# Layer norms worked off by chunk, cross-attention scores one group ahead, expert list before the matches

### What does this kernel compute?

```python
def _layernorm(x, axis=-1, eps=1e-05):
    m = jnp.mean(x, axis=axis, keepdims=True)
    v = jnp.var(x, axis=axis, keepdims=True)
    return (x - m) / jnp.sqrt(v + eps)

x = x + _L0_attn_ref(_layernorm(x, axis=-1), ...)
x = x + _L0_xattn_ref(_layernorm(x, axis=-1), ctx_1024, ...)   # softmax attention, 16 heads of 16
x = x + _L0_ffn_ref(_layernorm(x, axis=-1), ...)
...
x = x + _L3_ffn_ref(_layernorm(x, axis=-1), ...)   # top 2 of 8 experts, then a layer norm with gamma and beta
```

### What does the change do?

Norms: the second half of the pairs is added on POOL; the variance, the root, the reciprocal, the spread and the scaling go chunk by chunk, with their sums in the chunk's own PSUM bank; a one-element Sqrt runs on ACT ahead of the squares. In cross-attention the pairs on POOL and the squares' sums stand around the clearing of v, one key unit moves behind the norm's PE work, and the scores lead by one group instead of two in L0_xattn and L3_xattn (no mask, with an output projection); there the queries, the spread of the sums and DVE's row sums move with them. In the routed mixture the list of experts comes ahead of the weights and matches, the 32 lane comparisons become four, and in L3_ffn the first six bias products come ahead of or between the slot products. Cut to its core (`Norm` is changed as `layernorm` is):

```diff
 class Norm:
+    def later_pairs(self, pool):
+        for c in range(NCH // 2, NCH):
+            self.add_pair(self.nc.gpsimd, c).then_inc(self.later_pair_done.sem, 1)
...
-        mm.then_inc(self.var_done.sem, 1)          # variances: once, after all chunks
+    def variance(self, pe, c):
+        pe.wait_ge(self.centre_done.sem, self.centre_done.at(c + 1))
+        pe.wait_ge(self.pair_square_done.sem, self.pair_square_done.at(c + 1))
+        for t in range(self.CT):
+            mm = self.nc.tensor.matmul(self.core.psum[:, c, t:t + 1], self.pair_square[:, c, t * P:(t + 1) * P],
+                                       self.core.mean_w[:, 0:1], start=True, stop=True)
+        mm.then_inc(self.var_done.sem, 1)
+    def spread_scale(self, pe, c):
+        pe.wait_ge(self.rstd_done.sem, self.rstd_done.at(c + 1))
...
+    def scales(self, pe):
+        self.variance(pe, 0)
+        for c in range(1, NCH):
+            self.variance(pe, c)
+            self.spread_scale(pe, c - 1)
+        self.spread_scale(pe, NCH - 1)
     def squares(self, act):
+        self.nc.scalar.activation(self.table[:], self.core.eps[:], ACT.Sqrt)
         for c in range(NCH):
             ... Square of chunk c
+            if c >= 2:
+                deviation(c - 2)
+        deviation(NCH - 2)
+        deviation(NCH - 1)
     def centre(self, dve):
-        for c in range(NCH):
+        for c in range(NCH // 2):
             ... pair of chunk c
     def scale(self, dve):
+        invert(0)
         for c in range(NCH):
+            if c + 1 < NCH:
+                invert(c + 1)
             ... scale chunk c
 def cross_attention
+        AHEAD = 2 if mask is not None or not project else 1
...
+                norm.later_pairs(pool)
                 nc.gpsimd.memset(v_sb[:], 0.0).then_inc(v_zeroed.sem, 1)
+                norm.pair_squares(pool)
...
-                for u in range(EARLY):
+                for u in range(EARLY - 1):
                     kv_unit(u)
-                norm.variances(pe)
-                kv_unit(EARLY)
-                norm.spreads(pe)
+                norm.scales(pe)
+                for u in range(EARLY - 1, EARLY + 1):
+                    kv_unit(u)
...
-                    if g + 2 < NG:
-                        scores(g + 2)
+                    if g + AHEAD < NG:
+                        scores(g + AHEAD)
...
-                    sum_rows(g)
-                    if g + 2 < NG:
-                        prepare_scores(g + 2)
+                    if AHEAD == 2:
+                        sum_rows(g)
+                    if g + AHEAD < NG:
+                        prepare_scores(g + AHEAD)
                     if blk == 0 and n >= 1:
                         normalise(n - 1)
+                    if AHEAD == 1:
+                        sum_rows(g)
 def routed_mixture
-                    for c in range(K2):
-                        ins = nc.vector.tensor_scalar(lane[:, c, :], iota_lane, part[:, 1, c:c + 1], None, ALU.is_equal)
+                    for q in range(4):
+                        c = slice(q * 8, q * 8 + 8)
+                        nc.vector.tensor_tensor(lane[:, c, :], ..., ALU.is_equal).then_inc(lane_matched.sem, 1)
...
                 place_tiles()
+                find_experts()
                 weigh()
                 place_tokens()
                 split_weights()
                 match()
-                find_experts()
                 list_slots()
```

More of the change, by code:

```diff
@@ L183, in layernorm @@
         gb = st.buf("gamma_beta", [P, 2, KT])
+        table = st.buf("sqrt_table", [P, 1])
+        later_pair_done = st.count("later_pair_done")
         pair_done, pair_square_done = st.count("pair_done"), st.count("pair_square_done")
@@ L210, in _, with variance @@
             def _(pe):
-                for c in range(NCH):
[L212 to L215, removed]
+                def variance(c):
                     pe.wait_ge(pair_square_done.sem, pair_square_done.at(c + 1))
@@ L220, in _, with spread_scale @@
                     mm.then_inc(var_done.sem, 1)
-                for c in range(NCH):
+                def spread_scale(c):
                     pe.wait_ge(centre_done.sem, centre_done.at(c + 1))
@@ L227, in _, with deviation @@
                     mm.then_inc(spread.sem, 1)
+                for c in range(NCH):
+                    if c < NCH // 2:
+                        pe.wait_ge(pair_done.sem, pair_done.at(c + 1))
+                    else:
+                        pe.wait_ge(later_pair_done.sem, later_pair_done.at(c - NCH // 2 + 1))
+                    nc.tensor.matmul(ps[:, MEAN + c, :], core.mean_w[:], pair[:, c, :],
+                                     start=True, stop=True).then_inc(mean_done.sem, 1)
+                variance(0)
+                for c in range(1, NCH):
+                    variance(c)
+                    spread_scale(c - 1)
+                spread_scale(NCH - 1)
             @block.scalar
             def _(act):
+                def deviation(c):
+                    act.wait_ge(var_done.sem, var_done.at(c + 1))
+                    nc.scalar.activation(std[:, c], ps[:, VAR + c, 0:CT], ACT.Sqrt,
+                                         bias=core.eps[:, 0:1]).then_inc(std_done.sem, 1)
+                nc.scalar.activation(table[:], core.eps[:], ACT.Sqrt)
                 for c in range(NCH):
@@ L245, in _ @@
             def _(pool):
+                for c in range(NCH // 2, NCH):
+                    nc.gpsimd.tensor_tensor(pair[:, c], src[:, 0, tokens(c)], src[:, 1, tokens(c)],
+                                            ALU.add).then_inc(later_pair_done.sem, 1)
                 for c in range(NCH):
@@ L267, in _, with invert @@
                     dve.wait_ge(loaded.sem, loaded.at(32))
-                for c in range(NCH):
+                def invert(c):
                     dve.wait_ge(std_done.sem, std_done.at(c + 1))
                     nc.vector.reciprocal(rstd[:, c], std[:, c]).then_inc(rstd_done.sem, 1)
+                invert(0)
                 for c in range(NCH):
+                    if c + 1 < NCH:
+                        invert(c + 1)
                     dve.wait_ge(spread.sem, spread.at(c + 1))
@@ L288 @@
 class Norm:
+    CT = CH // P
     def __init__(self, st, src, dst, square=None, pairs=None):
@@ L295, in __init__ @@
         self.pair, self.pair_square = both[:, 0], both[:, 1]
-        self.std = st.buf("std", [P, T // P])
-        self.rstd = st.buf("rstd", [P, T // P])
-        self.pair_done, self.mean_done, self.centre_done = st.count("pair_done"), st.count("mean_done"), st.count("centre_done")
+        self.std = st.buf("std", [P, NCH, self.CT])
+        self.rstd = st.buf("rstd", [P, NCH, self.CT])
+        self.table = st.buf("sqrt_table", [P, 1])
+        self.pair_done, self.later_pair_done = st.count("pair_done"), st.count("later_pair_done")
+        self.mean_done, self.centre_done = st.count("mean_done"), st.count("centre_done")
         self.square_done, self.pair_square_done = st.count("square_done"), st.count("pair_square_done")
@@ L304, in tokens, with add_pair @@
         return slice(c * CH, (c + 1) * CH)
+    def add_pair(self, engine, c):
+        return engine.tensor_tensor(self.pair[:, c], self.src[:, 0, self.tokens(c)], self.src[:, 1, self.tokens(c)], ALU.add)
+    def later_pairs(self, pool):
+        for c in range(NCH // 2, NCH):
+            self.add_pair(self.nc.gpsimd, c).then_inc(self.later_pair_done.sem, 1)
     def means(self, pe):
         for c in range(NCH):
-            pe.wait_ge(self.pair_done.sem, self.pair_done.at(c + 1))
+            if c < NCH // 2:
+                pe.wait_ge(self.pair_done.sem, self.pair_done.at(c + 1))
+            else:
+                pe.wait_ge(self.later_pair_done.sem, self.later_pair_done.at(c - NCH // 2 + 1))
@@ L309, in means @@
             self.nc.tensor.matmul(self.core.psum[:, c, :], self.core.mean_w[:], self.pair[:, c, :],
                                   start=True, stop=True).then_inc(self.mean_done.sem, 1)
[L312 to L318, removed]
-        mm.then_inc(self.var_done.sem, 1)
@@ L321, in spreads @@
[L321 to L329, removed]
@@ L331, in squares @@
-    def squares(self, act):
+    def variance(self, pe, c):
[4 more added lines that the diff above has]
+                                       self.core.mean_w[:, 0:1], start=True, stop=True)
+        mm.then_inc(self.var_done.sem, 1)
+    def spread_scale(self, pe, c):
+        pe.wait_ge(self.rstd_done.sem, self.rstd_done.at(c + 1))
+        for t in range(self.CT):
+            mm = self.nc.tensor.transpose(self.core.psum[:, c, t * P:(t + 1) * P],
+                                          self.rstd[:, c, t:t + 1].to_broadcast([P, P]), self.core.ident[:])
+        mm.then_inc(self.spread.sem, 1)
@@ new lines, in scales, with deviation @@
+    def scales(self, pe):
+        self.variance(pe, 0)
+        for c in range(1, NCH):
+            self.variance(pe, c)
+            self.spread_scale(pe, c - 1)
```

(64 more changed lines are left out.)

12 lines of the change are left out of this document (5 added, 7 removed).

### What does the profiler show before the change?

How to read it: one execution, slowest core, us unless ns; L and a number is a source line. 1 busy time by engine, 2 the same in 40 slices (tenths; PEclk the granted TensorE clock), 3 DMA queues, 4 the chain that set the end, 5 groups by cost and what they waited for, 6 DMA issues and landing times. The chain is left out here.

```text
span 2545.2 us, 45482 instructions
## 1 busy us (share of the span) xinstructions
PE 2218.1 (87%) x18648; PEld 1630.2 (64%) x18648; DVE 1304.7 (51%) x1719; ACT 1001.4 (39%) x1745; POOL 508.9 (20%) x356
## 2 busy tenths in 40 slices
PE   5899988989887989968988599997899898799994
PEld 3566656667565653333465599995666665699993
DVE  3455536866685852247787422223677586411115
ACT  2566655630353544521165111211565464333331
POOL 1322311020232320001100122221344200222221
PEclk7899999999998999978998799997999999799996
DMA  6999970010000010005102466664000003455542
GB/s 203 317 319 329 335 223 18 1 35 1 26 2 20 1 51 1 0 1 132 35 1 112 159 222 226 219 216 167 2 2 2 18 1 138 150 185 179 178 148 103
DMA packets 209065, 284.84 MB, mean 112 GB/s; under 512 B 18496, under 2 KB 190160, under 8 KB 197216
## 3 DMA queue, kind: packets, MB, share of 16 engines
q1 hardware_dynamic: 201376, 261.48, 32.0%
q0 software_dynamic: 7488, 20.46, 2.4%
HBM read 201.56 MB, written 71.17 MB: 107 GB/s over the span
## 5 line engine op out<-in xcount | busy, mean ns | idle before, releaser
L2443 PE MATMUL psum<-L_ffn_tile_in,L_ffn_first 128*128 128x128 f32 x2964 | 347.0, 277 | 0.0
L2443 PEld LDWEIGHTS psum<-L_ffn_tile_in,L_ffn_first 128*128 128x128 f32 x2964 | 340.8, 194 | 0.1
L2481 PE MATMUL psum<-L_ffn_second,L_ffn_places 128*128 x1092 | 248.8, 379 | 1.2 <-DVE L_ffn_tile_out L2777 0.7
L2481 PEld LDWEIGHTS psum<-L_ffn_second,L_ffn_places 128*128 128x128 f32 x1092 | 201.5, 190 | 26.2 <-issue 2.0
L640 ACT COPY L_xattn_probsT<-psum 77x512 f32<-77x512 f32 x256 | 136.2, 582 | 115.5 <-PE psum L517 115.4
L2402 POOL DMA_INDIRECT L_ffn_out_rows<-L_ffn_tile_out,L_ffn_put_at x78 | 77.0, 987 | 438.5 <-ACT L_ffn_tile_out L2597 230.4
L2590 ACT ACTIVATE L_ffn_places<-psum,L_ffn_first 128x128 f32<-128x128 f32 x312 | 89.3, 370 | 188.8 <-PE psum L2443 188.8
L2777 DVE TENSOR_SCALAR L_ffn_tile_out<-psum,L_ffn_slot 128x256 f32<-128x256 f32 x39 | 18.9, 483 | 248.6 <-PE psum L2481 248.6
L517 PE MATMUL psum<-identity,L_xattn_probs 128*77 128x128 f32 x1024 | 140.5, 281 | 2.1 <-ACT L_xattn_probsT L640 2.1
L1286 POOL TENSOR_TENSOR L_attn_scores<-L_attn_scores,L_attn_max 128x1024 f32<-128x1024 f32 (+1 forms) x32 | 87.8, 2750 | 233.3 <-DVE L_attn_max L1551 233.3
L517 PEld LDWEIGHTS psum<-identity,L_xattn_probs 128*77 128x77 f32 x1024 | 116.5, 150 | 22.8 <-issue 16.7
(11 more groups left out here) (437 smaller groups left out, 4449.7 us busy)
## 6 DMA issues: line engine op xcount, KB each, us to landing
L_ffn_first<-in_L_ffn_first SPq DMA_DIRECT2D x39, 1408.0 KB, 6.5
L_ffn_first<-in_L_ffn_first SPq DMA_DIRECT2D x39, 1028.0 KB, 4.8
rel_scores<-L_attn_by_distance SPq DMA_DIRECT2D x16, 1024.0 KB, 9.4
L_attn_scores<-rel_scores SPq DMA_DIRECT2D x16, 1024.0 KB, 7.7
rel_probs<-L_attn_probs SPq DMA_DIRECT2D x16, 1024.0 KB, 8.3
L_attn_probs_by_distance<-rel_probs SPq DMA_DIRECT2D x16, 1024.0 KB, 7.5
L_attn_lagged<-L_attn_projected SPq DMA_DIRECT2D x64, 140.0 KB, 3.2
rel_scores<-L_attn_by_distance SPq DMA_DIRECT2D x16, 512.0 KB, 8.8
```

The lines of the kernel that those rows point to most:

```text
L2443: mm = nc.tensor.matmul(ps[:, bank, o:o + P], first[:, i % W1_BUFS, src[k]:src[k] + P], xT[:, i % 2, k, :], start=(k == 0), stop=(k == KT ...
L2481: mm = nc.tensor.matmul(ps[:, Y_BANK, 0:D], h[:, i % 2, m, :], second[:, bass.ds(e * (MT * D) + m * D, D)], start=(m == 0), stop=(m == MT ...
```

### How fast was the old version?

| | before |
|---|---|
| median of 3 runs | 2552.21 us (2545.89 to 2555.11) |
| profiled execution, its own time / span | 2547.08 us / 2545.2 us |
| PE busy | 2218.1 us (87%) |
| DVE busy | 1304.7 us (51%) |
| ACT busy | 1001.4 us (39%) |
| POOL busy | 508.9 us (20%) |
| mean granted PE clock, share of full speed | 0.926 |

### What did the forecast say?

Serial norms, with no engine full and blocks waiting for their scaled output, were taken as the bound. Norms 49 us, mixtures 6 us and the lead nothing sum to 55 us saved: 2497 us, range 2472 to 2528 us.

### Faster or slower?

Faster: a run takes 1.1% less time than it did.

| | before | after |
|---|---|---|
| median | 2552.39 us (2545.89 to 2555.11, 4 runs) | 2525.6 us (2521.06 to 2529.73, 4 runs) |
| ratio, 95% interval | | 0.989 [0.9868, 0.9912] |
| profiled execution: span | 2545.2 us | 2526.0 us |

What follows compares the result with a forecast made beforehand.

Steps and rivals of the forecast that it cites:

- 49 us for the norms: Fourteen norms, some less serial than L0_xattn's, were taken to save 3.5 us each, 49 us together.
- The step that failed first: Each norm is a serial stretch with no engine full, and its block waits for the scaled output; 19.56 us in L0_xattn.
- The tail of a norm: L0_xattn, centring's end to scaling's end: 12.54 us, 6.0 us by chunk; 4 us counted, as key units must still be done.
- The bare chain: Behind the last centring: one square, one sum on POOL, one scaling and small steps put at 2.5 us; 6.0 us.
- Half of the pairs on POOL: Each norm: two 0.63 us pairs off DVE give up to 1.2 us; POOL's pairs and PE's means leave 0.6 us.
- The lead of one group: Cross-attention groups: counted as nothing; PE busy 90.46 of 99 us at full clock, at most 8.5 us per block.
- The feared opposite: PE waits for maximum, difference and exponent, 2 us in 32 groups: 64 us, giving 2561 us; chance of slower 0.04.
- The mixture: Two routed mixtures: comparisons from 10.12 to 4.6 us, but experts' list and POOL's matches may delay; 3 us each, 6 us.

### Why the kernel got faster, and why by half of what was forecast

The main cause is the norm worked off by chunk: with every norm put back as it was, and everything else changed, the kernel took 0.9959 of the time before [0.9939, 0.9979], where the whole change takes 0.989, so the norms give about 17.6 us of 26.8 us. In the traces the two norms with gamma and beta are 4.2 us shorter each and the eight others outside cross-attention 1.8 us each, 22.7 us in all; the four cross-attentions lose 8.4 us of that again ahead of their groups. The second cause is the lead of one group: with a lead of two put back it took 0.9951 [0.9936, 0.9967], and the groups of two cross-attentions grew by 5.4 and 5.6 us. (The lead's share by ratio is 15.6 us. The two shares add up to more than the whole, as each is uncertain by some 7 us, so the times alone do not tell which is the larger. In the traces the groups of all four cross-attentions are 11.2 us shorter, against 22.7 - 8.4 = 14.3 us for the norms.)

The forecast was 49 us for the norms, 0 for the lead and 6 us for the mixture: right in direction, but the gain was half of what was forecast, and that the time lay inside the range was luck, as the terms' errors had opposite signs: with the lead of two put back, and so without the gain that was put at nothing, the kernel took 2534 us, beyond the range's end of 2528 us, on an occasion when the kernel before took 2546 us.

*The step that failed first: a block waits for the norm's scaled output, so what the norm saves, the block saves.* A block also waits for what stands behind the last root in ACT's and PE's queues. Over the twelve norms without gamma and beta, counted from the first pair, the scaling's end moved from 18.89 to 16.99 us, but the last root from 12.53 to 13.89 us: in eleven of them one root for all chunks came early, and the last of four comes late. In cross-attention the keys' copies and the Exp table's load follow that root on ACT, and two key units (four matmuls each, for the keys) follow the norm on PE. Before the change six of the copies stood ahead of the root, and PE did one of the two units ahead of the variances and the other between them and the spread. So the four norms there are shorter by 8.5 us in sum (78.0 to 69.5 us), and the groups still begin 8.4 us later. With the norms of before put back there alone, the first maxima came 9.3 us earlier in sum; with the norm kept by chunk and the keys' copies and one of the two key units put inside it, 7.2 us earlier. This shows the key work to be most of that loss. With all pairs back on DVE they came 5.0 us earlier; 7.2 and 5.0 us are more than was lost, so the two gains do not simply add up.

*The tail of a norm: 12.5 us to be cut by 4 us.* The tail (end of the centring to end of the scaling) was read off L0_xattn, where PE does a key unit inside it. Its mean over the twelve norms was 11.33 us, and 10.2 us in some. It fell to 8.68 us, near the 8.5 us that the sum asks for, but from a start that was lower: 2.65 us were won. The bare chain, estimated at 6.0 us with one scaling at its end, was not reached in any norm of the changed kernel; the shortest was 7.27 us, in L2_attn. Its end:

```profile
1148.62 0.95 PE L353 MATMUL psum<-mean_weights,attn_channel_tiles_added 128*128 128x1 f32 x8
...
1149.43 1.94 PE L360 MATMUL psum<-identity,L_attn_rstd 128*128 128x128 f32 x8
...
1150.61 2.35 DVE L414 TENSOR_TENSOR x_normed<-x_normed,psum 128x1024 f32<-128x1024 f32 x2 [0.41 <-PE psum L360]
```

PE's queue has the last chunk's variance ahead of the third chunk's spread. So the last two spreads come together, and the last two scalings run back to back, 2.35 us instead of one scaling of 1.15 us; it is so in all twelve norms.

Single norms also differ by PE's clock. In L3_ffn's norm after the change, the same eight matmuls for one chunk's variance take, in the timeline:

```profile
2130.82 1.02 PE L353 MATMUL psum<-mean_weights,L_ffn_tokens 128*128 128x1 f32 x8 [0.23 <-POOL L_ffn_tokens L390]
...
2132.53 1.84 PE L353 MATMUL psum<-mean_weights,L_ffn_tokens 128*128 128x1 f32 x8 [0.19 <-POOL L_ffn_tokens L390]
```

The windows of that stretch and of the short tail in L2_attn (us; busy time of PE, PEld, DVE, ACT and POOL with counts; granted clock as a share of full speed; DMA share, GB/s) show a clock of 0.53 and of 0.77:

```profile
2132.00:2141.00 9.00, 7.06 (x36) 6.04 (x37) 5.25 (x7) 2.33 (x6) 1.61 (x2) 0.53 1.01 428
1145.69:1152.96 7.27, 6.97 (x43) 5.82 (x44) 5.30 (x10) 1.89 (x5) 6.05 (x5) 0.77 0.01 3
```

Before the change it was 0.83 in the stretch of L3_ffn that answers to it:

```profile
2147.00:2157.00 10.00, 6.28 (x40) 5.81 (x40) 4.87 (x5) 3.80 (x5) 2.27 (x2) 0.83 1.01 424
```

There the whole norm is only 0.15 us shorter. Outside cross-attention, the four tails of the changed kernel with a clock of 0.53 to 0.58 took 9.16 to 9.67 us, the four with 0.69 to 0.77 took 7.27 to 7.74 us. Before the change the two with 0.56 took 11.48 and 11.69 us, and the three with 0.83 took 10.2 to 10.3 us. So a tail mostly at the lower level of the clock (1.2 GHz) took some 1.8 us longer after the change and some 1.4 us longer before. But such tails stand on both sides, and between like tails the saving is 2 to 3 us: the clock alone does not explain why it stayed below 4 us. How often a norm meets the lower level differs between executions; no run here sets it at will, so how much it cost in all stays open.

*Half of the pairs on POOL: 0.6 us less in each norm.* The centring of the twelve norms ended at 8.32 us instead of 7.56 us in the profiled executions, where a pair takes DVE 1.18 us beside POOL and 0.63 us alone; with all pairs put back on DVE it ended at 7.80 us, the time was the same (0.9892 against 0.989), and 5.0 us were won ahead of the cross-attentions' groups. The term was worth nothing, not 8 us.

*The lead of one group: nothing.* The bound that was given, 8.5 us per block as PE was busy 90.46 of 99 us, was sound; taking nothing within it had no reason behind it. About 5 us in each of two blocks came: L0_xattn's groups went from 111.95 to 107.39 us with the same matmuls at the same clock. The feared opposite, PE waiting 2 us in each group, did not come. PE's waits in the groups of L0_xattn, all that is not busy, fell from 12.1 to 8.3 us. One batch item (two groups) after:

```profile
450.86 1.44 DVE L753 TENSOR_REDUCE L_xattn_max<-psum 128x16 f32<-128x1232 f32 x1
...
452.81 1.04 PE L570 MATMUL psum<-identity,L_xattn_probs 128*77 128x128 f32 x8
...
453.69 0.69 DVE L787 TENSOR_TENSOR L_xattn_y<-psum,L_xattn_divisor 128x512 f32<-128x512 f32 x1
453.74 1.96 PE L544 MATMUL psum<-x_normed,L_xattn_wq 128*128 128x256 f32 x8
...
455.64 0.64 PE L581 MATMUL psum<-L_xattn_probsT,L_xattn_v 77*32 77x256 f32 x8
...
463.10 1.44 DVE L753 TENSOR_REDUCE L_xattn_max<-psum 128x16 f32<-128x1232 f32 x1
```

And before:

```profile
442.05 1.44 DVE L698 TENSOR_REDUCE L_xattn_max<-psum 128x16 f32<-128x1232 f32 x1 [1.53 <-PE psum L503]
...
444.01 1.04 PE L517 MATMUL psum<-identity,L_xattn_probs 128*77 128x128 f32 x8
...
444.89 0.69 DVE L732 TENSOR_TENSOR L_xattn_y<-psum,L_xattn_divisor 128x512 f32<-128x512 f32 x1
445.73 0.64 PE L528 MATMUL psum<-L_xattn_probsT,L_xattn_v 77*32 77x256 f32 x8 [0.69 <-DVE L_xattn_y L732]
...
451.50 1.97 PE L491 MATMUL psum<-x_normed,L_xattn_wq 128*128 128x256 f32 x8
...
455.02 1.44 DVE L698 TENSOR_REDUCE L_xattn_max<-psum 128x16 f32<-128x1232 f32 x1 [1.53 <-PE psum L503]
```

A batch item takes 12.24 us (450.86 to 463.10) instead of 12.97 us (442.05 to 455.02). Before, PE stood still ahead of the value product until DVE had normalised the item before, 0.69 us here and 4.8 us in seven times over the block. After, the next item's queries (1.96 us of PE's work, moved along with the lead) fill that place, and the wait is left once, 0.7 us; with the lead of two put back it was 4.8 us in seven times again. The lead itself, the queries' place and the row sums' place were changed together, and none was tried apart.

*The mixture: 3 us in each of two blocks.* Up to the end of the block, L2_ffn won 4.7 us behind its norm and L3_ffn lost 1.8 us; in the five experiments, which all keep the changed mixture, it was 2.7 to 6.2 us won and 0.6 to 3.9 us lost. In L3_ffn the slots came 6.6 us later: bias products of 4.1 us stand between the slot products, and POOL's matches, which the slots need, took up to 1.69 us each beside the wider comparisons instead of 0.71 us. No run put the mixture back alone, so its share of the time rests on these traces.

Not forecast: L0_ffn's part behind the norm grew by 3.4 us. In the 8 us behind its scaling the clock was 1.00 before and 0.50 after. The windows (columns as in the windows of the norms) before:

```profile
537.50:545.50 8.00, 6.89 (x39) 4.13 (x39) 6.95 (x10) 4.06 (x6) 7.93 (x5) 1.00 0.01 2
```

And after:

```profile
533.20:541.20 8.00, 6.47 (x23) 2.86 (x24) 3.74 (x2) 5.85 (x9) 8.00 (x6) 0.50 0.01 2
```

PE gets 23 matmuls done there instead of 39. The five traces with the norm by chunk in L0_ffn show a longer part there (116.5 to 120.2 us, with a clock of 0.50 to 0.73 in those 8 us) than the two with the norm of before (113.1 and 114.7 us, 1.00 and 0.79), but why the clock falls was not tested. Single traces differ by more than this elsewhere: the same code behind L0_attn's norm took 348.7 to 357.6 us.

### What carries over to other kernels?

When a serial stage is cut into chunks, look at what stands behind its steps in each engine's queue: the last chunk's step comes later than the single step did, and work that was hidden in the stage moves out to its end. Look also at the order of the chunks' steps in each queue: here the last chunk's first step stood ahead of the third chunk's last, and two scalings ended up behind each other. Read the saving off each instance of the stage, not off the longest, and judge it at the consumer's first instruction, not at the stage's last. A term that is bounded by 8.5 us is not nothing: say what would fill the engine's waits, and count that. Two engines adding from SBUF at once can take longer than one alone (3.50 us against 2.50 us for four pairs).

### What did the runs show of the hardware?

DVE and POOL slow each other down when both read SBUF. Two pairs on DVE beside two on POOL took 2.36 us and 3.12 us, where a pair alone takes DVE 0.63 us (2.50 us for four) and a sum of two such tiles alone takes POOL 1.24 us (4.96 us for four). Of DVE's two, the first, which began 0.38 us ahead of POOL's first, took 0.69 us and the second 1.76 us. The four together lasted from 384.76 to 388.26 us, 3.50 us; one after the other they would take an estimated 1.25 + 2.48 = 3.73 us from the times alone. POOL's slot products in L3_ffn show the same, in its timeline after:

```profile
2169.52 1.69 POOL L2468 TENSOR_TENSOR L_ffn_places<-L_ffn_tile_match,L_ffn_weights_of_both 128x312 f32<-128x312 f32 x1
2171.17 0.71 POOL L2468 TENSOR_TENSOR L_ffn_places<-L_ffn_tile_match,L_ffn_route_tables 128x312 f32<-128x312 f32 x1
```

The first ran beside the last of DVE's four wide comparisons, which ended at 2170.64 us; the second ran alone. Of the four comparisons, the first, which began 0.16 us ahead of POOL, took 1.22 us and the others 1.72 to 1.73 us; the match of 128x1248 just before them, also with both inputs in SBUF and with POOL idle, took 1.46 us. Before the change only DVE paid there: of the 32 narrow comparisons the eight beside POOL's eight products took 0.74 to 0.75 us and the others 0.27 to 0.28 us, and each product took 0.71 us.

The Trainium skill, SBUF — State Buffer, section "Who interferes with whom", says that "A DVE instruction with two SBUF inputs contends with a GpSimd instruction that reads SBUF". The trace agrees: 0.63 us became 1.18 us on DVE and 0.71 us became 1.69 us on POOL.
